# The experts' first products from float32r high and low parts, a longer ring of results, and a split placement step

## The chip, the cores and the metric

One core of a Trainium2 chip. The metric is device time in microseconds (us) of one execution. All profile rows come from one profiled execution of the kernel.

## The reference

Two residual blocks over 16 sequences of 128 tokens, 256 wide, in float32. Cut to what matters here, which is the last of the four sublayers, a mixture of 8 experts with the two best per token:

```python
x = x + tanh(g_xattn[0]) * wkv(layernorm(x), ctx)
x = x + tanh(g_ffn[0])   * mlp_and_peer(layernorm(x))        # MLP 256 -> 1024 -> 256, and 512 single-row experts
x = x + tanh(g_xattn[1]) * linear_attention(layernorm(x), ctx)
xf = layernorm(x)
scores = sigmoid(xf @ gate_w.T)
_, sel = top_k(scores + expert_bias, 2)
for e in range(8):                                           # rin: the tokens sorted by expert, times their score
    h = silu(rin @ w1[e].T) * (rin @ w3[e].T)                # 256 -> 128, twice: the "ups"
    out_sorted += m_e * (h @ w2[e].T)                        # 128 -> 256: the "down"
routed = zeros.at[tok_idx].add(out_sorted)
x = x + tanh(g_ffn[1]) * (routed + shared_expert(xf))
```

## The kernel before

**Order.** There is no planner. The program is one hand-written list of steps, SCHED, made of START, of the four MLP passes ("main" 0 to 3, four sequences each) with other steps put between their parts by PLAN, and of LAST. Each of the five engines (PE, ACT, DVE, POOL, SP) walks the whole list in the same order and issues its own part of every step; semaphores tie the engines together. An engine that waits therefore holds everything that stands behind it in its own list.

**The expert stage.** A token's row, scaled by its score, goes to a place in DRAM that is sorted by expert (step `send`: ACT scales rows, L1015 and L1016; POOL issues two indirect DMAs per tile of 128 tokens, L1506). Where it goes is worked out by DVE in step `place` (part 1): first the slots (written at L1407), then which expert owns each block of 128 sorted rows (`block_e`, L1410 to L1425). There are two groups: mains 0 to 2 make 31 blocks, in 16 pairs, and main 3 makes 15 blocks, in 8 pairs. The sorted rows come back as pairs of blocks: SP's `load_pair` (L1551) waits until all rows of the group have been sent.

**The step `blk n`** is a software pipeline over the 24 pairs. In one step PE transposes pair n (L613), makes the ups of pair n-1 (L629, after a read of each block's expert number at L620), transposes the hidden values of pair n-2 (L639), and makes the downs of pair n-3 (L648). A pair's ups are four float32 products of 128x256, and the trace holds two matmul instructions for each. ACT copies the transposed pair out of PSUM (L1028), applies silu (L1036), copies the transposed hidden values (L1045), and copies the downs into one of four result buffers (L1053), waiting until the rows of the pair four earlier have left (L1051). DVE copies the home address of each row out of the loaded pair (L1433), into one of six places that must have been used (HOMES), and multiplies the two halves of the ups (L1442). POOL sends each result block's rows to their homes by an indirect DMA (L1514). SP issues the load of pair n+3.

**The tail.** When all result rows of a group have landed, SP fetches them in token order (`fetch`, L1609), DVE adds the two rows of each token (`gather`, L1448 and L1449), SP stores.

**The experts' weights** are loaded during the MLP of main 3 (step `expert`, L1597 and L1598): as soon as unit e of that MLP has been used for the last time, expert e is loaded.

**The MLP's products** are made with a `three_pass` (L567) of float32r operands: each operand is held as a high part (copied to float32r by ACT) and a low part (what remains, subtracted by POOL at L1459 for weights and by DVE at L1255 for activations), and three products replace one:

```python
pe.matmul(out, wl, xh, start=first, stop=False, skip_group_check=True)
pe.matmul(out, wh, xl, start=False, stop=False, skip_group_check=True)
return pe.matmul(out, wh, xh, start=False, stop=final, skip_group_check=True)
```

The order of the work around the change, from LAST and from the end of the fourth MLP:

```python
12: "send 2 8 9 10",
13: "mlp 3 14 15, send 2 11, load 0 0 1 2",
...
blk 0 7, moe_in 3 2, blk 0 8, moe 3 0, blk 0 9, moe 3 1, place 3 0 1, blk 0 10, send 3 12 13, blk 0 11,
send 3 14 15, shared 2 0 1, blk 0 12 13 14 15 16 17 18 19 20, fetch 0 0 1,
```

Of the kernel before, what the change touches and what calls it, by code (L numbers as in the profile page):

```python
# [41 lines left out]
P = 128  # L42
NSEQ = 16
D = 256
# [33 lines left out]
HOMES = 6  # L78
# [39 lines left out]
def steps(text):  # L118

    out = []  # L120
    for item in text.split(","):
# [61 lines left out]
        3: "attn_in 2 2, place 0 0 1",  # L183
# [3 lines left out]
        7: "attn 2 9, place 1 0 1",  # L187
# [3 lines left out]
        11: "moe 2 0 1, place 2 0 1",  # L191
# [7 lines left out]
    blk 0 7, moe_in 3 2, blk 0 8, moe 3 0, blk 0 9, moe 3 1, place 3 0 1, blk 0 10, send 3 12 13, blk 0 11,  # L199
# [5 lines left out]
for f in range(NG):  # L205

    for part in range(1, MLP_UNITS + 2):
        SCHED.append(("mlp", f, part))
        if f == 0 and 1 <= part <= MLP_UNITS - 2:
            SCHED.append(("split", 0, part + 1))  # L210
        if f == NG - 1 and LAG + 2 <= part < LAG + 2 + IC:
            SCHED.append(("expert", 0, part - LAG - 2))
        if part in PLAN[("mlp", f)]:
            SCHED += steps(PLAN[("mlp", f)][part])
# [27 lines left out]
def build(nc, io):  # L242
    with ExitStack() as ctx:
# [123 lines left out]
        block_home = sb("block_home", [P, HOMES, 2], U32)  # L367
# [29 lines left out]
        x_block_t = [act_s[k][:, :].rearrange("p (c n) -> p c n", c=C) for k in range(2)]  # L397
        y_blocks = [act_s[2], act_s[3], v_t[0], v_t[1]]
# [49 lines left out]
        y_sent = [sem(f"y_sent{k}") for k in range(4)]  # L448
# [4 lines left out]
        experts_loaded = sem("experts_loaded")  # L453
        qf_ready = sem("qf_ready")
# [65 lines left out]
        def y_done(eng, n):  # L520

            for k in range(4):
                blocks = sum(pair_blocks(m) for m in range(k, n, 4))
                if blocks:
                    eng.wait_ge(y_sent[k], 16 * blocks)
# [17 lines left out]
        def _(pe):  # L543
# [78 lines left out]
            def block_ups(n, experts):  # L622

                freed(pe, (("blk", n), "T"))
                key = (("blk", n), "U")
                bank = open_bank(key)
                for j, e in enumerate(experts):
                    for c in range(C):
                        last = pe.matmul(bank[:, j * 2 * P:(j + 1) * 2 * P], x_block_t[n % 2][:, c, j * P:(j + 1) * P],  # L629
                                         up_e[:, bass.ds(e * UP + c * 2 * P, 2 * P)], start=c == 0, stop=c == C - 1)  # L630
                close_bank(key, last)
# [38 lines left out]
            for kind, g, part in SCHED:  # L670
# [194 lines left out]
                elif kind == "blk":  # L865
                    n = part
                    if n == 0:
                        pe.wait_ge(experts_loaded, 32 * NE)
                    if n < PAIRS:
                        transpose_blocks(n)  # L870
                    if 1 <= n <= PAIRS:
                        grp, i = pair_of(n - 1)
                        pe.wait_ge(owners_ready, grp + 1)
                        experts[n - 1] = [block_expert(n - 1, j) for j in range(pair_blocks(n - 1))]
                        block_ups(n - 1, experts[n - 1])
                    if 2 <= n <= PAIRS + 1:
                        transpose_hidden(n - 2)
                    if n >= 3:
                        block_downs(n - 3, experts[n - 3])
# [3 lines left out]
        def _(act):  # L883
# [27 lines left out]
            for kind, g, part in SCHED:  # L911
# [94 lines left out]
                elif kind == "send":  # L1006
# [4 lines left out]
                    for k in range(2):  # L1011
                        n = 2 * t + k
                        if n >= SENDS:
# [3 lines left out]
                                       scale=row_scale[:, t, k:k + 1]).then_inc(rows_scaled, 1)  # L1017
                elif kind == "blk":
# [3 lines left out]
                    if n < PAIRS:  # L1022
                        key = (("blk", n), "T")
                        bank = full(act, key)
                        if n >= 2:
                            full(act, (("blk", n - 2), "U"))
                        wide = pair_blocks(n) * P
                        act.activation(x_block_t[n % 2][:, :, 0:wide],  # L1028
                                       bank[:, :].rearrange("p (c n) -> p c n", c=C)[:, :, 0:wide],
                                       ACT.Copy).then_inc(free_sem(key), 1)  # L1030
# [15 lines left out]
                    if n >= 3:  # L1046
                        key = (("blk", n - 3), "D")
                        bank = full(act, key)
                        if n >= 7:
                            blocks = sum(pair_blocks(m) for m in range((n - 3) % 4, n - 3, 4))  # L1050
                            act.wait_ge(y_sent[(n - 3) % 4], 16 * blocks)  # L1051
                        wide = pair_blocks(n - 3) * D
                        act.activation(y_blocks[(n - 3) % 4][:, 0:wide], bank[:, 0:wide], ACT.Copy,  # L1053
# [4 lines left out]
        def _(dve):  # L1058
# [54 lines left out]
            for kind, g, part in SCHED:  # L1113
# [295 lines left out]

# [17 lines left out]
                elif kind == "blk":  # L1427
                    n = part
                    if n < PAIRS:
                        dve.wait_ge(blocks_loaded[n % 4], 16 * (n // 4 + 1))  # L1430
                        if n >= HOMES:
                            y_done(dve, n - HOMES + 1)
                        dve.tensor_copy(block_home[:, n % HOMES, 0:pair_blocks(n)].unsqueeze(2),  # L1433
                                        x_blocks[n % 4][:, 0:pair_blocks(n), D:].bitcast(U32)).then_inc(home_ready, 1)
# [18 lines left out]
        def _(pool):  # L1453
# [21 lines left out]
            for kind, g, part in SCHED:  # L1475
# [16 lines left out]
                elif kind == "split":  # L1492
                    split_low(part)
                elif kind == "clear":
# [13 lines left out]
                elif kind == "blk" and part >= 3:  # L1508
# [4 lines left out]
                    for j in range(pair_blocks(n)):  # L1513
                        pool.indirect_dma_start(  # L1514
                            y_rows, bass.IndirectOffsetOnAxis(ap=block_home[:, n % HOMES, j:j + 1], axis=0),
                            y_blocks[n % 4][:, j * D:(j + 1) * D], None, bounds_check=OUT_ROWS - 1,
                            oob_is_err=False).then_inc(y_sent[n % 4], 16)
# [3 lines left out]
        def _(sp):  # L1521
# [46 lines left out]
            for kind, g, part in SCHED:  # L1568
# [25 lines left out]
                elif kind == "expert":  # L1594
                    e = part
                    sp.wait_ge(down_done, unit_of(NG - 1, e) + 1)
                    sp.dma_start(up_e[:, e * UP:(e + 1) * UP], io["w_moe"][1 + e][:, 0:UP]).then_inc(experts_loaded, 16)  # L1597
# [99 lines left out]
```

## Time and profile before

| what | value |
|---|---|
| median of three runs | 562.98 us (562.88 to 564.57) |
| the profiled execution's own time | 562.4 us |
| its span in the trace | 560.6 us |
| mean granted TensorE clock | 0.952 |
| busy: PE, weight loads | 466.8 us (83%), 361.3 us (64%) |
| busy: DVE, ACT, POOL | 372.2 us (66%), 211.9 us (38%), 131.4 us (23%) |

The span is the time from the first to the last instruction that the profiler saw; the execution's own time holds what lies around it as well. Busy shares are means over the whole span, and stages differ, so what follows is read by stretches: windows give the busy time of each engine in a stretch, the chain follows the work that ended last back from the end, a timeline lists one engine's instructions in order, and the view of a line lists all its instructions and its waits. In the views of instructions, the length of a matmul includes its way through the array; the rate is read from start to start.

### The profile page before, as it was taken

The numbers are of one execution on the slowest core, as the hardware profiler recorded it, in microseconds if no ns is written. First come the engines' busy times: TensorE is split into PE (matmuls) and PEld (weight loads), VectorE is DVE, ScalarE is ACT, GpSimd is POOL, SyncE is SP. The second block draws the span as 40 slices with busy tenths as digits, with TensorE's granted clock in tenths as the row PEclk, the third lists the DMA queues.
The fourth block names the chain that finished last, engine by engine and source line by source line (L and its number), as shares of the span: only waits on it lengthen the run. The fifth ranks groups of instructions, "written<-read, shape, count | busy, mean of one in ns | idle before, by whom it ended". The sixth has DMA issues, their size and how long they took to land. (4 is left out here: it accounts for less than half of the span.)

```text
span 560.6 us, 7251 instructions
## 1 busy us (share of the span) xinstructions
PE 466.8 (83%) x2158; PEld 361.3 (64%) x2158; DVE 372.2 (66%) x1089; ACT 211.9 (38%) x419; POOL 131.4 (23%) x141
## 2 busy tenths in 40 slices
PE   1735979966998849989999998999886999869970
PEld 1432567854866738858878775787665788648860
DVE  5899766899855999575857687599574334511244
ACT  2501454620237111343153335534432446525540
POOL 3411103403001010000000010141550045456571
PEclk9967999999999989999999998999997999979995
DMA  8340002110000009600000000141514033225485
GB/s 291 115 169 0 2 28 86 56 57 0 2 0 2 0 1 284 178 2 0 1 0 2 1 0 1 39 138 46 156 68 123 20 100 114 81 98 177 124 255 186
DMA packets 32905, 42.03 MB, mean 75 GB/s; under 512 B 3420, under 2 KB 26719, under 8 KB 32866
## 3 DMA queue, kind: packets, MB, share of 16 engines
q1 hardware_dynamic: 29122, 33.14, 20.0%
q0 software_dynamic: 3744, 8.42, 4.2%
q8 instruction: 19, 0.31, 0.2%
q14 instruction: 20, 0.16, 0.1%
HBM read 24.98 MB, written 18.39 MB: 77 GB/s over the span
## 5 line engine op out<-in xcount | busy, mean ns | idle before, releaser
L593 PE MATMUL acc<-w_down,act_s 128*128 128x256 f32 x384 | 90.2, 381 | 0.9 <-DVE act_s L1287 0.9
L593 PEld LDWEIGHTS acc<-w_down,act_s 128*128 128x128 f32 x384 | 73.2, 192 | 12.7 <-DVE act_s L1287 1.3
L569 PE MATMUL ring<-xt_h,up_l 128*128 128x512 f32 x160 | 70.8, 443 | 10.4 <-ACT act_s L997 4.3
L997 ACT ACTIVATE act_s<-ring 128x512 f32<-128x512 f32 x48 | 28.7, 599 | 100.6 <-PE ring L571 100.5
L570 PE MATMUL ring<-xt_l,up_h 128*128 128x512 f32 x160 | 63.8, 399 | 0.0
L571 PE MATMUL ring<-xt_h,up_h 128*128 128x512 f32 x160 | 63.7, 398 | 0.0
L1481 POOL TENSOR_TENSOR rstd<-var_eps,minus_half 128x4 f32<-128x4 f32 x16 | 16.4, 1024 | 169.2 <-DVE var_eps L1085 154.8
L629 PE MATMUL ring<-up_e,act_s 128*128 x184 | 48.0, 406 | 4.7 <-issue 4.5
L1294 DVE TENSOR_TENSOR act_s<-ring,act_s 128x512 f32<-128x512 f32 x32 | 22.0, 689 | 35.0 <-PE ring L571 18.9
L1506 POOL DMA_INDIRECT x_rows<-main_a,slots x32 | 32.1, 1003 | 48.9 <-ACT main_a L1016 41.4
L569 PEld LDWEIGHTS ring<-xt_h,up_l 128*128 128x128 f32 x160 | 30.4, 190 | 18.6 <-ACT act_s L997 5.0
L629 PEld LDWEIGHTS ring<-up_e,act_s 128*128 128x128 f32 x184 | 35.6, 204 | 10.2 <-issue 5.7
L1514 POOL DMA_INDIRECT y_rows<-act_s,block_home x24 | 24.5, 1021 | 46.4 <-DVE block_home L1433 29.6
L571 PEld LDWEIGHTS ring<-xt_h,up_h 128*128 128x128 f32 x160 | 30.3, 190 | 7.3
L564 PE MATMUL ring<-small,xn 128*128 128x128 f32 x160 | 22.5, 289 | 14.9 <-DVE xn L1107 14.9
L570 PEld LDWEIGHTS ring<-xt_l,up_h 128*128 128x128 f32 x160 | 30.5, 190 | 6.5 <-issue 1.0
L564 PEld LDWEIGHTS ring<-small,xn 128*128 128x128 f32 x160 | 19.7, 149 | 17.3 <-issue 9.5
L705 PEld LDWEIGHTS ring<-v_x,k_e 128*128 128x128 f32 x64 | 10.7, 225 | 27.1 <-DVE k_e L1171 24.6
L705 PE MATMUL ring<-v_x,k_e 128*128 128x136 f32 x64 | 12.7, 331 | 18.1 <-DVE k_e L1171 18.1
L1514 POOL DMA_INDIRECT y_rows<-v_t,block_home x22 | 22.1, 1003 | 20.7 <-issue 9.4
L1076 DVE BATCH_NORM_STATS2 stats<-x_nat 128x6 f32<-128x256 f32 x64 | 22.4, 412 | 4.9 <-DMA x_nat<-in_x 4.6
L1442 DVE TENSOR_TENSOR pair_rep<-ring,pair_rep 128x256 f32<-128x256 f32 (+1 forms) x12 | 4.8, 401 | 29.8 <-ACT pair_rep L1036 29.8
(254 smaller groups left out, 954.1 us busy)
## 6 DMA issues: line engine op xcount, KB each, us to landing
main_b<-x_rows SPq DMA_DIRECT2D x22, 257.0 KB
x_rows<-v_t SPq DMA_DIRECT2D x1, 3983.5 KB, 17.2
x_nat<-in_x SPq DMA_DIRECT2D x8, 256.0 KB, 4.5
stage<-in_w_mlp SPq DMA_DIRECT2D x8, 256.0 KB, 2.6
up_e<-in_w_moe SPq DMA_DIRECT2D x8, 256.0 KB
q_pad<-y_rows SPq DMA_DIRECT2D x4, 512.0 KB
gate_pad<-y_rows SPq DMA_DIRECT2D x4, 512.0 KB
out_x<-x_nat SPq DMA_DIRECT2D x8, 256.0 KB
```

Source lines behind the costliest of these rows:

```text
L564: last = pe.transpose(bank[:, t * P:(t + 1) * P], xn[n % 2][:, t, c * P:(c + 1) * P], ident)
L569: pe.matmul(out, wl, xh, start=first, stop=False, skip_group_check=True)
L570: pe.matmul(out, wh, xl, start=False, stop=False, skip_group_check=True)
L571: return pe.matmul(out, wh, xh, start=False, stop=final, skip_group_check=True)
L593: last = pe.matmul(acc[t // 2][:, t % 2, :], act_s[n % RING][:, tok], w_down[:, u, :], start=u == 0 and t % 2 == 0, stop=final, skip_group ...
L629: last = pe.matmul(bank[:, j * 2 * P:(j + 1) * 2 * P], x_block_t[n % 2][:, c, j * P:(j + 1) * P], up_e[:, bass.ds(e * UP + c * 2 * P, 2 * ...
L705: last = pe.matmul(bank[:, c * KVW:(c + 1) * KVW], k_e[n % 2][:, c * P:(c + 1) * P], v_x[n % 2][:, c, :], start=True, stop=True)
L997: act.activation(act_s[n % RING][:, :], bank[:, :], ACT.Silu).then_inc(free_sem((step, "A", u)), 1)
L1076: last = dve.bn_stats(stats[:, n, t, :], x_nat[:, b, :])
L1294: free((step, "B", u), dve.tensor_tensor(s[:, :], bank[:, :], s[:, :], ALU.mult))
L1506: pool.indirect_dma_start(x_rows[group_of(g)], bass.IndirectOffsetOnAxis(ap=slots[:, t, k:k + 1], axis=0), to_send[n % SENDS], None).then_ ...
L1514: pool.indirect_dma_start(y_rows, bass.IndirectOffsetOnAxis(ap=block_home[:, n % HOMES, j:j + 1], axis=0), y_blocks[n % 4][:, j * D:(j + 1 ...
```

## The change

- The up weights of each expert are held as a high part (ACT copies it into the memory of the MLP's low parts) and a low part (POOL subtracts, into the memory of the MLP's high parts, which is also where the expert is loaded). Both happen in the step `expert`, one MLP part after the load; from expert 2 on, the load waits for the low part of the expert two earlier.
- The transposed pair is held as a high part (ACT) and a low part (DVE, a subtraction out of PSUM that then frees the bank). The ups are `three_pass` products: 12 instructions per pair.
- Six result buffers in place of four; a home column for each of the 24 pairs, so that the copy of homes no longer waits for an older one's use. DVE copies the homes one step earlier.
- The second half of `place` part 1 becomes part 2; in main 3 it follows `blk 0 10`.

```diff
-HOMES = 6
+RESULTS = 6
...
-        3: "attn_in 2 2, place 0 0 1",
+        3: "attn_in 2 2, place 0 0 1 2",
...
-    blk 0 7, moe_in 3 2, blk 0 8, moe 3 0, blk 0 9, moe 3 1, place 3 0 1, blk 0 10, send 3 12 13, blk 0 11,
+    blk 0 7, moe_in 3 2, blk 0 8, moe 3 0, blk 0 9, moe 3 1, place 3 0 1, blk 0 10, place 3 2, send 3 12 13, blk 0 11,
...
-        if f == NG - 1 and LAG + 2 <= part < LAG + 2 + IC:
+        if f == NG - 1 and LAG + 2 <= part <= LAG + 2 + IC:
...
-        x_block_t = [act_s[k][:, :].rearrange("p (c n) -> p c n", c=C) for k in range(2)]
-        y_blocks = [act_s[2], act_s[3], v_t[0], v_t[1]]
+        x_block_h, x_block_l = ([half[:, k, :].rearrange("p (c n) -> p c n", c=C) for k in range(2)] for half in (xt_h, xt_l))
+        expert_h, expert_l = up_l, up_h
+        y_blocks = [act_s[2], act_s[3], v_t[0], v_t[1]] + [
+            kv_sum[:, MAIN_FIRST[g] + 2:MAIN_FIRST[g] + GT, :].rearrange("p b m -> p (b m)")[:, 0:GN] for g in (1, 2)]
...
@@ PE @@
-                        last = pe.matmul(bank[:, j * 2 * P:(j + 1) * 2 * P], x_block_t[n % 2][:, c, j * P:(j + 1) * P],
-                                         up_e[:, bass.ds(e * UP + c * 2 * P, 2 * P)], start=c == 0, stop=c == C - 1)
+                        cols = bass.ds(e * UP + c * 2 * P, 2 * P)
+                        rows = slice(j * P, (j + 1) * P)
+                        last = three_pass(bank[:, j * 2 * P:(j + 1) * 2 * P], x_block_h[n % 2][:, c, rows],
+                                          x_block_l[n % 2][:, c, rows], expert_h[:, cols], expert_l[:, cols],
+                                          c == 0 and j == 0, c == C - 1)
...
-                        pe.wait_ge(experts_loaded, 32 * NE)
+                        pe.wait_ge(experts_loaded, 16 * NE)
+                        pe.wait_ge(ups_low, NE)
...
@@ ACT @@
+                elif kind == "expert" and part > 0:
+                    x = part - 1
+                    cols = slice(x * UP, (x + 1) * UP)
+                    act.wait_ge(ups_loaded[x % 2], 16 * (x // 2 + 1))
+                    act.activation(expert_h[:, cols], up_e[:, cols], ACT.Copy).then_inc(ups_high, 1)
...
-                        act.activation(x_block_t[n % 2][:, :, 0:wide],
+                        act.activation(x_block_h[n % 2][:, :, 0:wide],
                                        bank[:, :].rearrange("p (c n) -> p c n", c=C)[:, :, 0:wide],
-                                       ACT.Copy).then_inc(free_sem(key), 1)
+                                       ACT.Copy).then_inc(block_high, 1)
...
-                        if n >= 7:
-                            blocks = sum(pair_blocks(m) for m in range((n - 3) % 4, n - 3, 4))
-                            act.wait_ge(y_sent[(n - 3) % 4], 16 * blocks)
+                        if n >= RESULTS + 3:
+                            blocks = sum(pair_blocks(m) for m in range((n - 3) % RESULTS, n - 3, RESULTS))
+                            act.wait_ge(y_sent[(n - 3) % RESULTS], 16 * blocks)
...
@@ DVE @@
+                    for n in range(part + (part > 0), min(part + 2, PAIRS)):
+                        dve.wait_ge(blocks_loaded[n % 4], 16 * (n // 4 + 1))
+                        dve.tensor_copy(block_home[:, n, 0:pair_blocks(n)].unsqueeze(2),
+                                        x_blocks[n % 4][:, 0:pair_blocks(n), D:].bitcast(U32)).then_inc(home_ready, 1)
                     n = part
                     if n < PAIRS:
-                        dve.wait_ge(blocks_loaded[n % 4], 16 * (n // 4 + 1))
-                        if n >= HOMES:
-                            y_done(dve, n - HOMES + 1)
-                        dve.tensor_copy(block_home[:, n % HOMES, 0:pair_blocks(n)].unsqueeze(2),
-                                        x_blocks[n % 4][:, 0:pair_blocks(n), D:].bitcast(U32)).then_inc(home_ready, 1)
+                        wide = pair_blocks(n) * P
+                        bank = full(dve, (("blk", n), "T"))
+                        dve.wait_ge(block_high, n + 1)
+                        dve.tensor_tensor(x_block_l[n % 2][:, :, 0:wide],
+                                          bank[:, :].rearrange("p (c n) -> p c n", c=C)[:, :, 0:wide],
+                                          x_block_h[n % 2][:, :, 0:wide].bitcast(F32),
+                                          ALU.subtract).then_inc(free_sem((("blk", n), "T")), 1)
...
@@ POOL @@
+                elif kind == "expert" and part > 0:
+                    x = part - 1
+                    cols = slice(x * UP, (x + 1) * UP)
+                    pool.wait_ge(ups_high, x + 1)
+                    pool.tensor_tensor(expert_l[:, cols], up_e[:, cols], expert_h[:, cols].bitcast(F32),
+                                       ALU.subtract).then_inc(ups_low, 1)
...
@@ SP @@
-                    sp.dma_start(up_e[:, e * UP:(e + 1) * UP], io["w_moe"][1 + e][:, 0:UP]).then_inc(experts_loaded, 16)
+                    if e == IC:
+                        continue
+                    if e >= 2:
+                        sp.wait_ge(ups_low, e - 1)
+                    sp.dma_start(up_e[:, e * UP:(e + 1) * UP], io["w_moe"][1 + e][:, 0:UP]).then_inc(ups_loaded[e % 2], 16)
```

## Rows read from the trace of the kernel before

**Rows 1.** Windows: us, busy time (count) by engine; PEclk granted clock; DMA share, GB/s
```profile
441.00:481.00 40.00, 39.55 (x224) 33.54 (x223) 17.12 (x74) 21.48 (x41) 14.85 (x15) 1.00 0.30 91
...
491.00:503.00 12.00, 7.68 (x32) 5.72 (x29) 1.58 (x3) 2.15 (x7) 7.76 (x8) 0.75 0.28 100
503.00:541.00 38.00, 36.57 (x189) 31.42 (x190) 10.44 (x30) 22.10 (x51) 22.09 (x22) 0.94 0.56 169
```

**Rows 2.** Chain that ended last: start us, us, what
```profile
419.78 2.68 DMA x_rows<-main_a,slots
...
427.81 0.66 PE ring L613 x4
...
429.55 3.77 PE ring L629 x8
...
444.74 1.86 PE ring L807 x16
...
451.00 1.99 PE ring L629 x8
...
492.55 4.71 another core or an unknown queue
497.31 5.67 another core or an unknown queue
...
528.13 0.44 PE ring L613 x4
528.56 1.73 PE ring L629 x8
...
531.38 0.44 PE ring L613 x4
...
535.77 0.70 ACT v_t L1053
...
548.46 2.13 DMA y_rows<-v_t,block_home
```

**Rows 3.** Timeline of PE, the MLP's products: start us, us, line, shape
```profile
395.85 0.41 PE L570 MATMUL ring<-xt_l,up_h 128*128 128x512 f32 x1
...
396.79 0.39 PE L571 MATMUL ring<-xt_h,up_h 128*128 128x512 f32 x1
```

**Rows 4.** Instructions of L629, PE's sequencer: whole span, then two stretches (us)
```profile
L629 PEldq FUSED_REGOPS  x92: 46/46/51, 429.4 to 537.0; - x92
...
L629 PEldq FUSED_REGOPS  x4: 46/48/51, 524.5 to 524.9; - x4
...
L629 PEldq FUSED_REGOPS  x5: 46/51/51, 524.5 to 527.1; - x5
```

**Rows 5.** Groups by form on DVE: busy us, mean ns; idle before
```profile
L1255 DVE TENSOR_TENSOR xt_l<-ring,xt_h 128x512 fp32r<-128x512 f32 x8 | 5.2, 686 | 1.1 <-ACT xt_h L957 1.1
```

**Rows 6.** Timeline of DVE, 450 to 453 us
```profile
450.68 0.42 DVE L1325 SCALAR_TENSOR_TENSOR gate_pad<-gate_pad,k_e 128x256 f32<-128x256 f32 x1
```

**Rows 7.** Timeline of DVE, 484 to 489 us
```profile
485.49 0.17 DVE L1407 CAST slots<-kv_sum 128x8 uint32<-128x8 f32 x1
...
487.31 0.16 DVE L1425 CAST block_e<-owner 1x15 uint32<-1x15 f32 x1
```

**Rows 8.** Timeline of PE, 483 to 489 us
```profile
484.70 1.99 PE L629 MATMUL ring<-up_e,act_s 128*128 x8
488.16 0.44 PE L639 MATMUL ring<-small,pair_rep 128*128 128x128 f32 x2 [1.48 <-DVE pair_rep L1442]
```

**Rows 9.** Groups by form on POOL: busy us, mean ns; idle before
```profile
L1459 POOL TENSOR_TENSOR up_l<-stage,up_h 128x512 fp32r<-128x512 f32 x8 | 10.5, 1314 | 23.7 <-ACT up_h L888 23.7
```

**Rows 10.** Timeline of POOL, 410 to 422 us: [idle before, releaser]
```profile
410.91 0.96 POOL L1506 DMA_INDIRECT x_rows<-main_a,slots  x1 [9.42 <-ACT main_a L1016]
...
419.78 0.96 POOL L1506 DMA_INDIRECT x_rows<-main_a,slots  x1 [0.30 <-issue]
```

**Rows 11.** What DVE's home copies (L1433) waited for: us, times
```profile
  DMA y_rows<-v_t,block_home: 2.6, 2
```

**Rows 12.** Timeline of ACT, 519 to 522 us
```profile
520.49 0.69 ACT L1053 ACTIVATE v_t<-ring,small 128x512 f32<-128x512 f32 x1 [1.66 <-remote]
```

## What I predict, and why

> **What bounds the kernel now.** I read first the busy time by stretches, because the change touches only the last fifth of the program. From 441 to 481 us PE is busy 39.55 of 40 us and from 503 to 541 us 36.57 of 38, at a granted clock near full; between them lies a hole, 491 to 503 us, with PE busy 7.68 of 12 us [rows 1]. Then the chain of waits: where the stretches are full it runs along PE. The bare round of a pair of blocks (transposes, ups, hidden transposes, downs) is 531.38 - 528.13 = 3.25 us, of which the ups are 1.73 us for eight matmuls, 0.216 us each [rows 2]. Ahead of that, the chain passes through POOL's last row sends, the DMA behind them and the load of a pair of blocks, up to the first transposes at 427.81 us [rows 2]; the ups right after them ran at the lower clock, 3.77 us for eight where 1.73 is the full-speed time [rows 2]. At 492.55 and 497.31 us it holds 4.71 and 5.67 us of a wait that the profile cannot name [rows 2]. Behind the last PE work the tail belongs to POOL: from 535.77 us on, the chain goes through its row DMAs to the last landing that begins at 548.46 us [rows 2]. So what shortens PE's ups pays in the two full stretches, if nothing else in those rounds takes its place; what lengthens POOL's queue ahead of the sends is paid once, in full.
>
> The profiled execution took 562.4 us (span 560.6); the median of the runs is 562.98, so I add 0.6 us to what the sum gives on the profiled time.
>
> **Three products in place of one.** A float32 product is recorded here as two instructions; a pair had 8, it gets 12 float32r matmuls of 128x256. No row shows that shape. The MLP's float32r matmuls of 512 columns follow each other in 0.94 us from the first of five starts to the last, 0.235 us each [rows 3]. A float32 instruction of 256 columns takes 0.216, so per column float32r costs half, and about 0.02 us stand above that. From below: half of 0.216, 0.108 us, nothing fixed. From above: 0.108 + 0.02 = 0.128 us; a floor from loading the weights cannot lie higher than the 0.116 us at which 16 float32 instructions of 136 columns went by (1.86 us) [rows 2]. A value as slow as float32's own 0.216 is excluded by the same row, as short matmuls do get shorter. I take 0.128, since float32r's own row has the surplus: 12 x 0.128 = 1.54 against 1.73, -0.19 us per pair. At 0.108 it is 1.30, -0.43.
>
> The Trainium skill, "TensorE: Matmul & The Clock Gate", section "Back-to-back issue gap", has for a single matmul N/2.4 + 2.5 ns; by it 256 columns take 109 ns and the pair 1.31 us. Its figure for 512 columns is 216 ns, and the row here reads 235, so this trace does not agree there.
>
> **PE's instruction stream.** Each ups matmul call picks its expert by a register, and computes an address for that. The trace holds 92 such computations for 46 blocks, two per block, four per pair; four lie between 524.5 and 524.9 us, 0.13 us apart; the fifth, first of the next pair, starts at 527.1 [rows 4]. Between there is nothing to wait for, so the stream needs 2.6 us for a round that lasts 3.25 on PE. With twelve calls it needs more. If the two products that share an address (both read the high part at the same columns) share its computation, there are eight: 2.6 + 4 x 0.13 = 3.1 us, just about the new round of 3.06. If each call computes its own: 2.6 + 8 x 0.13 = 3.6, above the old round. From below, four would leave 2.6. I take eight, because calls with identical operands are the plain case for sharing, but no row shows it; both ends stay in the range.
>
> **Where the saving lands.** The first pair's ups run at the lower clock, where 256 columns take as long as 512 at the full one, 0.235: 12 x 0.235 = 2.8 against 16 halves of float32, eight times 0.43 = 3.45: -0.6 us. The second pair's: -0.2. In the stretch from 503 to 541 us, nine rounds lie on the chain; their new length is the stream's 3.08 rather than PE's 3.06, so 9 x -0.17 = -1.5.
>
> The rounds between (441 to 481 us) I cost at zero net, and here is what eats their nine savings. DVE gets a new subtraction per pair, 128x512 out of PSUM, 0.69 us by the MLP's same form [rows 5], and the ups wait for it. DVE is not free there: it carries the attention's tiles. The fourth pair's ups start at 451.00 us [rows 2], while DVE finishes the attention tile begun at 450.68 only at 451.10 [rows 6]; that pair's home copy and subtraction would be done about 451.9 at best, a loss of 0.9. At main 3's placement DVE runs a chain of short steps; it wrote the slots at 485.49 and ends at 487.31 us [rows 7], and the eleventh pair's ups, at 484.70 now, would have to wait until 486.6; but PE stood then anyway until 488.16 for DVE [rows 8], so that costs nothing, and putting placement's second half behind the block step takes 1.8 us of DVE work from ahead of that product. The moved half issues DVE instructions alone, no DMA and nothing on another queue; who waits for it is PE's reading of group 1's expert numbers, not before the seventeenth pair. At a third place, before the seventh pair, DVE holds the moments of the last sequences. Bounds for the stretch: nine times -0.23 = -2.1 if DVE is always in time; +0.8 if each of the three places loses 0.9. Zero is near the middle.
>
> **The split of the experts.** ACT copies eight tiles of 128x512 (about 0.6 us each), POOL subtracts eight, 1.31 us each [rows 9], in the MLP of main 3. POOL had stood 9.42 us ahead of the sends at 410.91 [rows 10], and PE bounds that part, so seven are hidden; without that cover they would cost 9.2 us. The eighth stands in POOL's order between the sends of tokens' tiles 10 and 11, in a train that runs one DMA per 0.96 + 0.30 us [rows 10] and whose end releases the pair loads. It costs 1.31 + 0.30 = +1.6 us. From below 1.3 (no gap), from above 1.9 (one of the gap at both sides). SP's loads of experts now wait for POOL's subtractions; behind a waiting load stand only SP's next loads, not needed until the first pair. ACT's copies wait for those loads, and a late one would hold ACT's routing work behind it; that case has a small chance below. DVE's home copy one step earlier waits for a load that is issued three rounds ahead and lands in 4 us: zero.
>
> **Ring and homes.** Six results in place of four, and no reuse of homes: the waits removed are DVE's for the row DMAs, 2.6 us in two cases [rows 11], and ACT's 1.66 us at 520.49 [rows 12]. PE's rounds at that place were 3.25 all the same, so zero; and POOL's train sets the tail whatever the ring. Less than zero is possible, at most the 1.66.
>
> **Sum**: +1.6 - 0.6 - 0.2 + 0 - 1.5 = -0.7 us: 561.7 on the profiled time, 562.3 as a median.
>
> **Rivals.** *The stream bounds the rounds (slower).* Twelve address computations a pair, 3.6 us against 3.25: nine rounds x 0.32 = +2.9 in place of -1.5. It decides as soon as the stream passes 3.25 us, that is from ten computations on. Sum +1.6 - 0.6 - 0.2 + 2.9 = +3.7: 566.7 us. For it: one computation for each call in the rows; against it: nothing shown, only identical addresses.
>
> *The products are at the low price and addresses shared fully (faster).* 0.108 us and four computations: nine rounds x -0.43 = -3.9, first pair -0.85, second -0.4, sends +1.6: -3.5, 559.4 us. A rule like the one cited gives 109 ns. Against it: the float32r row's surplus.
>
> *The hole closes.* If the nameless waits of 4.71 and 5.67 us [rows 2] come from a collision in time that the shifted order breaks, up to 8 us go: about 554. For it only that nothing explains them; against it, POOL's row DMAs and main 3's sends meet there as before.
>
> *Nothing changes:* the products cost what they save and DVE's lateness and the sends cancel: within the main case's range.
>
> **How the numbers follow.** Main case 0.45, its own range 560.8 to 564.0; stream rival 0.28, low price 0.17, hole 0.06, and 0.04 for other waits (a late expert load ahead of ACT's work, some 2 us). A difference of 0.3%, 1.7 us, is about what the measurement can tell: faster is below 561.3, slower above 564.7. Faster: 0.08 of the main case, 0.14 of the low price, 0.06 hole: 0.28. Slower: 0.26 of the stream, 0.08 of the main case with DVE late at every place, 0.02: 0.36. The rest 0.36. The range 558.5 to 568.0 takes in the stream rival and the low price, and leaves the hole out.
>
> **What would show it.** Starts of float32r matmuls of 256 columns 0.128 us apart; eight address computations per pair and a late round of 3.1 us (3.6 with twelve); one POOL subtraction inside the train of sends and the first pair's load 1.6 us later; DVE's subtraction ahead of the fourth ups; the hole still there; the tail as before. I am wrong if the late rounds do not change in the direction of the stream's length, or if the hole moves.

## The result, and the profile after

The changed kernel takes 570.61 us (median of 9 runs, 568.56 to 571.52) against 563.0 (10 runs): a ratio of 1.0134, 95% interval 1.0115 to 1.0154. It is slower by 7.6 us, above the range that was forecast. The profiled execution of it was a quick one, 567.0 us (span 565.1); a second trace of a usual one (e1 below) took 571.8.

The windows that answer to [rows 1], in the same columns:

```profile
441.00:481.00 40.00, 37.41 (x253) 33.11 (x252) 21.87 (x81) 21.78 (x42) 14.16 (x15) 1.00 0.30 91
491.00:503.00 12.00, 3.76 (x28) 3.27 (x26) 1.58 (x3) 3.02 (x9) 7.86 (x9) 0.87 0.28 100
503.00:541.00 38.00, 33.02 (x213) 29.37 (x214) 14.36 (x36) 19.71 (x45) 18.75 (x19) 0.91 0.41 124
```

Inside the hole, 491 to 503 us, PE is busy for half of the time that it was before, and in the stretch behind it PE stands for 5 of 38 us, where it stood for 1.4.

**The products came out as costed.** The timeline of PE in a late round (start, length) and the list of the sequencer's instructions for the two lines of the ups:

```profile
530.98 0.28 PE L576 MATMUL ring<-up_h,xt_h 128*128 x1
...
532.15 0.28 PE L577 MATMUL ring<-up_l,xt_h 128*128 x1
...
534.11 0.38 PE L575 MATMUL ring<-up_l,xt_l 128*128 x1 [0.15 <-issue]
```
```profile
L575 PEldq FUSED_REGOPS  x92: 46/46/51, 433.3 to 543.0; - x92
```
```profile
L576 PEldq ALU_OP  x92: 32/32/42, 433.4 to 543.1; - x92
```

Ten intervals in 1.17 us: 0.117 us a product. 92 + 92 address computations for 46 blocks are eight per pair, four of them short. The next pair's ups start at 537.20 us, so an undisturbed round is 3.09 us, where it was 3.25 [rows 2].

**The front.** POOL's timeline at the end of the sends (answers to [rows 10]), then DVE's and POOL's while main 2's tokens are given their experts:

```profile
421.74 0.96 POOL L1535 DMA_INDIRECT x_rows<-main_a,slots  x1 [0.30 <-issue]
422.73 1.28 POOL L1521 TENSOR_TENSOR up_h<-up_e,up_l 128x512 fp32r<-128x512 f32 x1
...
425.46 0.96 POOL L1535 DMA_INDIRECT x_rows<-main_a,slots  x1 [0.30 <-issue]
```
```profile
397.81 2.01 DVE L1302 TENSOR_TENSOR act_s<-act_s,host_s 128x256 f32<-128x256 f32 x2
...
405.10 1.57 DVE L1349 TENSOR_SCALAR s_b<-s_e 128x32 f32<-128x32 f32 x1 [1.56 <-ACT s_e L990]
```
```profile
397.90 1.28 POOL L1521 TENSOR_TENSOR up_h<-up_e,up_l 128x512 fp32r<-128x512 f32 x1
...
405.35 1.27 POOL L1521 TENSOR_TENSOR up_h<-up_e,up_l 128x512 fp32r<-128x512 f32 x1
```

The subtraction inside the train is there, as forecast. The last send, however, starts 5.7 us later than before, not 1.6. The reason is on DVE: an operation of 128x32 takes 1.57 us and ends with POOL's subtraction (406.67 and 406.62 us); the two products at 397.81 take 2.01. Without a subtraction beside them (e4, below) the same operations take 0.18 and 0.76. In all, seven of POOL's eight subtractions stand beside a DVE operation that takes 0.3 to 1.4 us longer than before. PE pays as well. The chain that ended last, before the change and after it:

```profile
386.61 1.34 issue
...
389.35 1.73 PE acc L593 x8
```
```profile
387.06 2.77 issue
...
391.52 3.09 PE acc L599 x8
...
405.10 1.59 DVE s_b L1349
```

PE stands 1.4 us longer, and from about 391 to 394 us the granted clock is at 1.2 GHz, the lower of its two levels (its mean from 388 to 398 us is 0.83, and 1.00 before), so that eight products take 3.09 us in place of 1.73. Later the held operation of DVE is itself a piece of the chain.

**The hole.** ACT's and POOL's timelines, PE's below:

```profile
491.92 0.69 ACT L1068 ACTIVATE v_t<-ring,small 128x512 f32<-128x512 f32 x1 [1.78 <-remote]
...
503.30 0.60 ACT L1043 ACTIVATE xt_h<-ring 128x512 fp32r<-128x512 f32 x1 [8.36 <-remote]
503.79 0.38 ACT L1051 ACTIVATE pair_rep<-ring 128x256 f32<-128x256 f32 x1
```
```profile
488.87 0.96 POOL L1535 DMA_INDIRECT x_rows<-main_a,slots  x1 [0.30 <-issue]
...
500.34 0.96 POOL L1535 DMA_INDIRECT x_rows<-main_a,slots  x1 [0.30 <-issue]
505.88 1.00 POOL L1543 DMA_INDIRECT y_rows<-v_t,block_home  x1 [4.58 <-DVE block_home L1447]
```
```profile
486.92 0.39 PE L575 MATMUL ring<-up_l,xt_l 128*128 x1 [1.77 <-DVE xt_l L1454]
...
491.24 0.60 PE L619 MATMUL ring<-small,main_b 128*128 128x128 f32 x4
...
504.84 0.57 PE L575 MATMUL ring<-up_l,xt_l 128*128 x1 [10.08 <-DVE xt_l L1454]
```

PE had finished pair 12's transposes at 491.84 us; ACT, idle for 8.36 us, copies them at 503.30. The trace also records when each semaphore was raised, and the signal of these transposes stands there at 503.28 us: it is the signal that comes late. So the ups of pair 12 start at 504.84, behind the hole. Before, ACT's wait came in two pieces [rows 2], and between them pair 12 was copied and its ups ran inside the hole. Three shorter waits of the same nameless kind follow in the chain:

```profile
514.03 2.71 another core or an unknown queue
...
523.38 2.11 another core or an unknown queue
525.53 2.23 another core or an unknown queue
```

### The profile page after: what moved, and what is told of

Read it like the earlier page. It is cut to its first block and busy times, and to the rows that moved or that the text cites. A ratio compares the mean times of both kernels' runs of the same rounds, so it can differ in the third digit from the quotient of the medians.

```text
span 565.1 us, 7571 instructions
## 1 busy us (share of the span) xinstructions
PE 461.1 (82%) x2250; PEld 360.7 (64%) x2250; DVE 394.3 (70%) x1113; ACT 215.7 (38%) x427; POOL 141.9 (25%) x149
## 5 line engine op out<-in xcount | busy, mean ns | idle before, releaser
L599 PE MATMUL acc<-w_down,act_s 128*128 128x256 f32 x384 | 91.8, 386 | 0.3 <-DVE act_s L1302 0.3
L599 PEld LDWEIGHTS acc<-w_down,act_s 128*128 128x128 f32 x384 | 74.7, 195 | 12.7 <-DVE act_s L1302 0.7
L575 PE MATMUL ring<-up_l,xt_l 128*128 x92 | 28.6, 311 | 17.8 <-DVE xt_l L1454 16.5
L1454 DVE TENSOR_TENSOR xt_l<-ring,xt_h 128x512 fp32r<-128x512 f32 (+1 forms) x24 | 16.0, 667 | 23.6 <-ACT xt_h L1043 23.1
L575 PEld LDWEIGHTS ring<-up_l,xt_l 128*128 128x128 f32 x92 | 17.8, 194 | 21.1 <-issue 21.0
L577 PE MATMUL ring<-up_l,xt_h 128*128 x92 | 26.3, 286 | 0.0
L576 PE MATMUL ring<-up_h,xt_h 128*128 x92 | 26.2, 285 | 0.0
L1543 POOL DMA_INDIRECT y_rows<-act_s,block_home x16 | 15.8, 990 | 40.7 <-DVE block_home L1447 31.7
```

The source lines that it names most:

```text
L599: last = pe.matmul(acc[t // 2][:, t % 2, :], act_s[n % RING][:, tok], w_down[:, u, :], start=u == 0 and t % 2 == 0, stop=final, skip_group ...
L1454: dve.tensor_tensor(x_block_l[n % 2][:, :, 0:wide], bank[:, :].rearrange("p (c n) -> p c n", c=C)[:, :, 0:wide], x_block_h[n % 2][:, :, 0: ...
L1543: pool.indirect_dma_start(y_rows, bass.IndirectOffsetOnAxis(ap=block_home[:, n, j:j + 1], axis=0), y_blocks[n % RESULTS][:, j * D:(j + 1) ...
```

## The experiments

Ratios are to the kernel before, on the same chip, with 95% intervals; each hundredth is 5.6 us. "Less" is less than the changed kernel's 1.0134. The kernel before was timed again with each of four groups of runs (e1 to e4, e5 to e8, e9 to e12, e13 to e15).

**e1, the changed kernel again**, without an edit.

> The changed kernel once more, for the trace of a usual execution: the one traced so far took 567.0 us, its timed runs 568.6 to 571.5. Theory A (the experts' split): the 3 us more lie before 441 us: the first pair's ups and the attention products behind them run at the lower clock, because the row sends end 5 us late and leave PE idle ahead of them; from 441 us on the trace is as before, shifted. Theory B (the late handovers between 490 and 530 us): up to 441 us the trace is the same, and the 3 us more lie in waits of ACT for products that PE had finished.

1.0137 (1.0094 to 1.0181). The windows and PE's timeline of its first ups:

```profile
425.00:441.00 16.00, 12.05 (x50) 8.88 (x51) 9.39 (x26) 4.07 (x7) 4.13 (x4) 0.79 0.39 123
```
```profile
437.23 0.39 PE L575 MATMUL ring<-up_l,xt_l 128*128 x1 [1.24 <-DVE xt_l L1454]
```

Against the first trace 2.2 us stand already when main 1's slots are written (387.67 to 385.46 us), from the programs' common part ahead of the experts. Of the rest, the clock of 425 to 441 us is the difference: 0.79 here, 1.00 in the first trace. So theory A's place is right. The wait of 8.4 us in the hole is here as well, so theory B holds beside it, not against it. Set against the trace before, with the 1.55 us taken off by which e1 is later already ahead of the experts' work (POOL's rstd at 335.60 and 334.04), e1 is 2.9 us late at pair 9's ups, 4.9 at pair 13's, 7.6 at pair 19's and 7.8 at the end: one part of the loss lies ahead of the hole, one in it and one behind it.

**e2, the rest without the products**: ring, home columns, placement, early home copy on the kernel before; float32 ups.

> The kernel before with the ring of six, the home columns, the earlier home copy and the split placement step, but with the float32 ups and no split of experts or pairs. Theory A: nothing of the loss is here, 563 us within 1. Theory B, and a third, C (the regrouping of placement and ring moves POOL's row DMAs against PE's products and so lengthens the hole): 565 to 568 us, with the twelfth pair's ups behind the hole as in the changed kernel.

0.9988 (0.9964 to 1.0011): neutral. Theory C falls; the loss as a whole comes with the products and their splits.

**e3 and e4, POOL's subtractions away.** e3 gives them to DVE, in the same step; e4 leaves the low parts of the weights out:

```diff
e3
-                    pool.tensor_tensor(expert_l[:, cols], up_e[:, cols], expert_h[:, cols].bitcast(F32),
+                    dve.tensor_tensor(expert_l[:, cols], up_e[:, cols], expert_h[:, cols].bitcast(F32),
e4
-                    pool.tensor_tensor(expert_l[:, cols], up_e[:, cols], expert_h[:, cols].bitcast(F32),
-                                       ALU.subtract).then_inc(ups_low, 1)
+                    pool.memset(expert_l[:, cols].bitcast(F32), 0.0).then_inc(ups_low, 1)
```

> The changed kernel with the experts' low parts subtracted by DVE instead of POOL. If POOL's subtractions hold DVE's tiles and the train of sends (theory A), the train ends earlier, by the 4 us of held tiles and the 1.3 us inside the train, less some 5 us of DVE's own eight subtractions of 0.7 us: 567 to 570 us, and no DVE operation before 425 us takes 0.7 us or more above its usual length. Theory B: 570 to 571 us, no change.

> The changed kernel with POOL writing zeros where the experts' low parts would be: that part of the products is left out, every instruction of PE, ACT and DVE stays. Theory A: the two-input subtraction on POOL was what held DVE and the sends; last send at about 421 us, time 564 to 567 us. Theory B: the loss is in the later handovers, 569 to 571 us.

e3: 1.0064 (1.0038 to 1.0090), 3.9 us less than the changed kernel; DVE's operation of 128x32 takes 0.18 us again. e4: 1.0016 (0.9990 to 1.0043), 6.6 us less than the changed kernel. DVE's timeline in e4, and POOL's:

```profile
398.48 0.76 DVE L1302 TENSOR_TENSOR act_s<-act_s,host_s 128x256 f32<-128x256 f32 x2
402.03 0.18 DVE L1349 TENSOR_SCALAR s_b<-s_e 128x32 f32<-128x32 f32 x1 [2.79 <-issue]
```
```profile
419.36 0.96 POOL L1534 DMA_INDIRECT x_rows<-main_a,slots  x1 [0.30 <-issue]
```

No operation is held, and the last send starts where it did before. Writing without reading, 0.54 us on POOL, held nothing. That zeros as operands change the clock is not seen: its mean over the timed runs is 0.945, and 0.944 in the changed kernel. Even so the kernel does not win: its ups of pair 11 start 5.9 us earlier than before (485.55 to 491.49), those of pair 13 only 3.0 earlier, those of pair 19 at the same time.

**e5, the train of row DMAs broken.** Sends 14 and 15 of main 3 go behind pair 13:

```diff
-    send 3 14 15, shared 2 0 1, blk 0 12 13 14 15
+    blk 0 12 13, send 3 14 15, shared 2 0 1, blk 0 14 15
```

> The changed kernel with main 3's sends of tiles 14 and 15, and the shared expert's products behind them, moved from ahead of the step of pair 12 to behind that of pair 13. Theory D (PE's signals do not pass while POOL issues row DMAs without a pause, and come through in one burst about 3.0 us after the last of the train has started, 500.34 to 503.28 us in the changed kernel): the train ends four DMAs earlier, about 495.2 us, and the silu of pair 11 starts at about 498 us instead of 503.8; the time falls by 2 to 4 us, to 567 to 569. Theory E (the new handover of each pair from ACT to DVE to PE is what the late rounds cost): 570 to 571 us, as before the edit.

1.0132 (1.0084 to 1.0179): no gain in time, a miss. In the trace, ACT's and POOL's timelines show what theory D said:

```profile
497.21 0.60 ACT L1043 ACTIVATE xt_h<-ring 128x512 fp32r<-128x512 f32 x1 [2.87 <-remote]
500.19 0.38 ACT L1051 ACTIVATE pair_rep<-ring 128x256 f32<-128x256 f32 x1 [2.38 <-remote]
```
```profile
497.63 1.00 POOL L1543 DMA_INDIRECT y_rows<-v_t,block_home  x1 [0.30 <-issue]
502.27 0.98 POOL L1543 DMA_INDIRECT y_rows<-v_t,block_home  x1 [3.65 <-ACT v_t L1068]
...
511.24 0.96 POOL L1535 DMA_INDIRECT x_rows<-main_a,slots  x1 [0.30 <-issue]
```

The train now pauses after the DMA of 497.63, and 2.56 us after its start the handover is there; the hole ends 3 us earlier than in the changed kernel. But a second train runs from 502 to 512 us, and the rows of pair 16 leave with its last DMA: pair 15's ups start at 517.95 us, 4.5 later than in the kernel before and 2.0 later than in the changed one. The gain was given back there.

**e6, the order of PE's signals.** Only the shared products move:

```diff
-    send 3 14 15, shared 2 0 1, blk 0 12 13 14 15
+    send 3 14 15, blk 0 12 13, shared 2 0 1, blk 0 14 15
```

> The changed kernel with the shared expert's products of main 2 moved from ahead of the step of pair 12 to behind that of pair 13; the sends stay. In the trace their signal is the one that passed during the hole, at 499.7 us, and the signals of pair 12's transposes and of pair 11's ups stood behind it until 503.3 us. Theory D, if signals keep their order: the transposes of pair 12 pass in its place, at about 499.7 us or before, the ups of pair 12 run inside the hole, and the time falls by 1 to 3 us, to 568 to 570. Theory E: no change, 570 to 571 us.

1.0100 (1.0063 to 1.0138), 1.9 us less, with intervals that still overlap, so the gain in time is not shown by itself. ACT and POOL:

```profile
496.56 0.57 ACT L1043 ACTIVATE xt_h<-ring 128x512 fp32r<-128x512 f32 x1
505.11 0.38 ACT L1051 ACTIVATE pair_rep<-ring 128x256 f32<-128x256 f32 x1 [7.97 <-remote]
```
```profile
502.08 0.96 POOL L1535 DMA_INDIRECT x_rows<-main_a,slots  x1 [0.30 <-issue]
```

ACT copies pair 12 as soon as it has scaled its rows, its ups run in the hole at 498.08 us, and the burst comes 3.03 us after the start of the train's last DMA (2.96 in the changed kernel).

**e7, without the pairs' low part**: DVE subtracts nothing, ACT frees the bank, the product reads the high part again.

```diff
-                                          x_block_l[n % 2][:, c, rows], expert_h[:, cols], expert_l[:, cols],
+                                          x_block_h[n % 2][:, c, rows], expert_h[:, cols], expert_l[:, cols],
...
-                                       ACT.Copy).then_inc(block_high, 1)
+                                       ACT.Copy).then_inc(free_sem(key), 1)
```

> The changed kernel without the low part of the pairs: DVE's subtraction is left out, ACT frees the bank, and the product that read the low part reads the high part again, so PE's instructions are the same in number and kind. Theory E: the late rounds come back to the length that PE and its stream allow, the ups of pair 12 run in the hole, 565 to 567 us. Theory D: the hole stays 8 us for pair 12's copy, and the gain is the three places where DVE was late and a part of the rounds after the hole, 1 to 2 us: 568 to 570 us.

1.0049 (1.0026 to 1.0073), 4.8 us less: nearer to theory E. PE's timeline:

```profile
485.28 0.38 PE L575 MATMUL ring<-up_l,xt_h 128*128 x1
...
495.75 0.38 PE L575 MATMUL ring<-up_l,xt_h 128*128 x1 [2.48 <-issue]
```

Pair 10's ups no longer wait for DVE, and pair 12's run in the hole. Both theories may meet here: being late by one DVE step can put PE's signals into the train. The recorded signals fit that. In the changed kernel the signal of pair 8's downs comes 2.2 us late, that of the shared products 8.3, and pair 12's only with the burst; here, as in the kernel before, the downs' is on time, and pair 12's passes within the train, at 494.98 us (497.26 before). But e7 takes DVE's step away from all 24 pairs, so its 4.8 us are not pair 10's alone.

**e8, cover for the front**:

```diff
-    attn_in 3 2, blk 0 0 1, attn 3 0 1 2 3, blk 0 2,
+    attn_in 3 2, blk 0 0, attn 3 0 1 2 3, blk 0 1 2,
```

> The changed kernel with the step of pair 1 (which holds the first pair's ups) behind the first four attention steps of main 3 instead of ahead of them, so that PE has 9 us of attention products to make while the delayed sends and loads arrive. If the delay of the sends by POOL's subtractions is what the front part of the loss is (theory A), it is covered: the first ups come at about 435 us, the second behind them, and 4 to 6 us of the time go, 565 to 567 us. If not, within 1 us of 570.5.

1.0078 (1.0049 to 1.0107), 3.1 us less, a little short of what was expected: the first ups come at 442.41 us and not at 435, and pair 12's still come behind the hole, at 505.49 us.

**e9, pair 10 ahead of placement**:

```diff
-    place 3 0 1, blk 0 10, place 3 2, send 3 12 13,
+    place 3 0, blk 0 10, place 3 1 2, send 3 12 13,
```

> The changed kernel with the step of pair 10 ahead of the DVE part of main 3's placement instead of behind its first half, so that DVE subtracts pair 10's low part before the chain of short placement steps. Theory D with the order of signals: the ups of pair 10 come at about 485 us (relative to a start of the ninth as in the changed kernel) instead of 487, the signals of pair 8's downs and pair 9's hidden transposes pass before POOL's train of twelve row DMAs begins, and the ups of pair 12 run inside the hole; main 3's sends start 1.3 us later. Net 1 to 3 us less: 567 to 569 us where the changed kernel has 570. If the hole's length alone decides, it ends 1.3 us later and the time is 570 to 572 us.

1.0089 (1.0067 to 1.0112), 2.5 us less, as expected, but not by the way expected. PE:

```profile
488.09 0.38 PE L575 MATMUL ring<-up_l,xt_l 128*128 x1 [2.02 <-DVE kv_sum L1411]
...
500.31 0.39 PE L575 MATMUL ring<-up_l,xt_l 128*128 x1 [3.62 <-DVE xt_l L1454]
```

Pair 10's ups are as late as without the edit: they now wait for placement on DVE (L1411). Pair 12's run in the hole all the same, so the lateness of pair 10 does not decide that alone. What differs is the train: POOL pauses for 1.30 us, from 494.52 to 495.82 us, where it waits for ACT, and the signal of pair 12's transposes is raised at 498.69 us. That the pause lets it pass is not tested.

**e10 to e12, better orders.** e10: the eight subtractions on POOL behind the sends, with e8's and e6's moves. e11: e3, e6 and e8 together. e12: e2 and e8, float32 ups. The edit of e10 beside the moves:

```diff
+    low 0 0 1 2 3 4 5 6 7, blk 0 0,
...
-                elif kind == "expert" and part > 0:
-                    x = part - 1
+                elif kind == "low":
+                    x = part
...
-                        sp.wait_ge(ups_low, e - 1)
+                        sp.wait_ge(ups_high, e - 1)
```

> The changed kernel with all eight low-part subtractions of the experts on POOL behind the row sends of main 2 and the moments of main 3's attention, where DVE has little to do; the step of pair 1 behind four attention steps, and the shared products behind pair 13. Theory A: up to 421 us the trace is the kernel before's (last send at about 420 us, no DVE tile held), the first ups come at about 435 us under cover of the attention products, and with pair 12's ups inside the hole the time is 559 to 563 us. If the subtractions hold DVE there as well, or the late rounds lose on their own, 564 to 567 us.

> The changed kernel with the experts' low parts subtracted by DVE in the MLP of main 3, the step of pair 1 behind four attention steps, and the shared products behind pair 13: three edits that each took 2 to 4 us by themselves. If they add up: 569.8 - 3.5 - 2.6 - 2.4, about 561 us. If the first two are the same gain (both cover the sends' delay): 563 to 565 us.

> The kernel before with the ring, home columns and split placement, float32 ups, and the step of pair 1 behind four attention steps: the order of the last runs without the three products. If PE's wait for the first loads (424 to 429 us) is covered as well there, 558 to 560 us, and the products are then worth what stands between this run and the ones that have them; if that wait is only moved, 562 us.

e10: 1.0039 (1.0017 to 1.0061), the worse end; its first ups came at 438.28 us, 3 us later than in e12. The last send is early (418.90 us), but now DVE's layernorm is held beside POOL's eight subtractions (421.52 to 431.55 us), four operations that took 1.38 us before:

```profile
421.81 4.93 DVE L1123 TENSOR_SCALAR xn<-x_nat,mv,rstd 128x256 f32<-128x256 f32 x4
```

e11: 0.9960 (0.9940 to 0.9981): the gains add up. **e12: 0.9900 (0.9880 to 0.9921), 557.0 us, the fastest of all and a little below what was expected, with the old float32 ups.** PE's timeline there:

```profile
426.00 0.63 PE L614 MATMUL ring<-small,main_b 128*128 128x128 f32 x4
426.90 3.67 PE L781 MATMUL ring<-xt_f_pad,wqg 128*128 128x512 f32 x8 [0.27 <-issue]
...
435.23 1.89 PE L630 MATMUL ring<-up_e,act_s 128*128 x8
```

The wait for the second pair's load [rows 2] is gone, and with it the lower clock behind it (1.00 from 425 to 441 us, where it was 0.79).

**e13 to e15, what adds up.** e13: e4 and e9 together. e14: e11 with zeros for the weights' low parts. e15: e8's move alone on the kernel before.

> Two edits at once on the changed kernel: zeros written in place of the experts' low parts (POOL's subtractions are left out, and with them that part of the products) and the step of pair 10 ahead of the DVE part of main 3's placement. If the front cost (POOL's subtractions) and the middle cost (DVE late at pair 10, and so pair 12 out of the hole) are two separate causes, their gains of 1.2% and 0.45% add up and the kernel comes out at about 0.997 of the kernel before, 560 to 561 us: the saving of the products, as it had been forecast. If they are one cause, or a third one remains, it stays at 1.000 to 1.003.

> The order of e11 (step of pair 1 behind four attention steps, shared products behind pair 13) with zeros written by POOL in place of the experts' low parts. Against e11 (0.996 of the kernel before) it gives the price of DVE's eight subtractions, some 2 us by their length and place: 0.992. Against e12 (0.990, float32 ups in the same order) it gives what the three products are worth when the weights' split is free: below 0.990 if they pay, above if the pairs' own split costs more than the products save.

> The kernel before with one edit, the step of pair 1 behind four attention steps. If ring, home columns and placement are worth nothing (e2), this comes out as e12 did, 0.990. If the ring pays once the rounds come closer together, 0.993 to 0.996.

e13: 0.9979 (0.9950 to 1.0008): 1.18 and 0.45 hundredths add up within the interval, so front and hole are two costs. e14: 0.9946 (0.9920 to 0.9972). Against e11 (0.9960) DVE's eight subtractions cost nothing that the intervals can tell, where some 2 us had been expected. It is above e12 with the intervals just touching: no gain from the products is seen even with the weights' split free. The order is not quite the same, though, as e14 has e6's move and e12 has not. Up to pair 11's ups e14 was 0.5 us ahead of e12 (483.59 to 484.09); behind the hole, at pair 13's, it was 5.2 us back. e15: 0.9941 (0.9917 to 0.9965): ring and placement, worth nothing alone, bring some 0.4% once the front is covered, again with intervals that just touch.

## Why the prediction was wrong

**Products, right.** 0.117 us where I took 0.128; eight computations; round 3.09 for 3.08 (for which the text's own working, 2.6 + 4 x 0.13, gives 3.12). The nine rounds up to 481 us, put at zero net, took 38.88 us from pair 1's ups to pair 9's, where they had taken 38.73. The first pair's -0.6 could not be seen, as its ups ran at the full clock in both traces. The stream rival, which I gave the slower end, did not happen. The Trainium skill's formula ("TensorE: Matmul & The Clock Gate", "Back-to-back issue gap") gives 109 ns; the row shows 117.

**Subtractions of the experts, wrong in size: +1.6 was forecast, the whole price by e4 is 6.6 us.** The step that failed: "PE bounds that part, so seven are hidden". I looked at POOL's idle time and at PE, not at DVE, which works out the routes there and whose operations stood still beside POOL's (0.18 us became 1.57). Seven such holds of 0.3 to 1.4 us, PE's longer stand and the lower clock behind it, ACT's copy ahead of the row scaling and the subtraction in the train made the sends 5.7 us late; how the 5.7 divide among these I have not separated, and what they cost at the end depends on the clock behind them (e1).

The Trainium skill, "SBUF — State Buffer", section "Who interferes with whom", states that a DVE operation with two SBUF inputs contends with a GpSimd operation that reads SBUF, not with one that only writes it, and that between GpSimd and a DVE operation in a two-port mode the first to issue blocks the other for its whole instruction. The rows agree in that the 1.57 us end with the 1.27 us subtraction and the writes of e4 held nothing; which issued first they do not show, as DVE's recorded start, 405.10 us, lies ahead of POOL's, 405.35.

**Pair 10 behind placement, wrong: "so that costs nothing".** The time of its ups was right (486.6 forecast, 486.92 measured). But with those 1.8 us more of PE's signals fall into POOL's train (that of pair 8's downs, on time before, is 2.2 us late), and pair 12 drops out of the hole. e7 takes this wait away, with that of every other pair, and gains 4.8 us; e9 keeps it, and pair 12 comes through all the same, past a pause of the train. So that the one brings the other is argued from these two, and the price of the 1.8 us alone is not shown.

**The hole, wrong: it stayed in length but not in content.** I had it the same as before; it lets one pair less through. Nine rounds were to bring -1.5; from pair 13's ups to pair 19's it took 20.45 us instead (510.31 to 530.76) where it had been 18.14 (507.01 to 525.15), with nameless waits again. The recorded signals of PE come up to 3.2 us late in this stretch, and up to 1.8 before. How much of that is the train of result rows and how much the hole's aftermath, I have not separated; by e13 some of it stays. The products are not needed for it: e2, with float32 ups, takes 21.90 us for the same six rounds (504.61 to 526.51), and e11, with the three products, 18.71 (504.28 to 522.99).

**Right:** the ring and homes at zero, in this order of steps (e2; not in e12's); the fourth pair's ups behind DVE, at 452.47 us, 1.5 later than before, of which 0.6 stood already at the third pair's; I had 0.9.

**Open:** why PE's signals do not pass while POOL issues row DMAs back to back, why now and then one does, and what makes the rounds behind the hole longer.

## What to carry to other kernels

Before an elementwise step is put on an engine with idle time, look at which engine shares something with it at that moment; here POOL's free time was DVE's. Where a train of row DMAs on POOL delays PE's signals, put the products that others wait for ahead of those that nobody waits for (e6); breaking the train brought no time here (e5). And a faster product buys nothing while its pair waits in a handover: the move of one step, which only filled a wait of PE, was worth 0.6% (e15), and 1.0% with the ring and the split placement beside it (e12), with the products as they were.

## What the hardware showed unexpectedly

While POOL issues main 3's row DMAs 0.3 us apart, PE's signals are raised late. In the changed kernel's trace the shared products end at 491.40 us and their signal is raised at 499.73; pair 12's transposes end at 491.84 and theirs comes at 503.28; the four that end from 493.24 to 494.76 follow by 503.56, in the order in which the products ended. That burst comes about 3 us after the start of the train's last DMA (ACT goes on 2.96, 3.03 and 2.56 us after it in the changed kernel, e6 and e5). DVE waits for the first of these signals as ACT does for the others, so the delay is not ACT's. The kernel before does the same: products that end from 493.39 to 494.91 us are signalled from 502.98 to 503.14.

Not every train does this. During the eight sends from 410.91 to 420.74 us in the kernel before, PE's four recorded signals come 0.01 to 0.02 us behind their products.
